# A graph network's block build and attention sums: operands moved from SBUF into PSUM, a ring of three banks, four buffers of maxima

**Profile.** The page is one execution under the profiler, slowest core; times in us unless marked ns, Lnnn a source line. Parts: engine busy times, 40 slices in busy tenths (PEclk is TensorE's granted clock), DMA queues, the critical chain, the costliest instruction groups (busy, mean ns, idle before and its releaser), DMA issues. The chain is left out here.

```text
span 16901.6 us, 153867 instructions
## 1 busy us (share of the span) xinstructions
PE 5598.7 (33%) x31198; PEld 5138.7 (30%) x31199; DVE 6588.5 (39%) x9884; ACT 4957.1 (29%) x10070; POOL 9685.1 (57%) x8608
## 2 busy tenths in 40 slices
PE   1000000000000266666630000789545445555554
PEld 0000000000000155555520000789544444355543
DVE  6802003666300466666656665430223223311212
ACT  0000001333200122222223332000266665366664
POOL 2875777888877288888840001000177776277775
PEclk9999999999999766767665555889766666665565
DMA  3345333333200244444433333558433333322224
GB/s 83 66 110 160 108 108 105 134 136 135 68 2 4 53 137 138 139 135 138 138 107 135 134 131 102 179 190 272 138 79 79 80 80 68 83 53 53 53 53 47
DMA packets 1106708, 1779.94 MB, mean 105 GB/s; under 512 B 635695, under 2 KB 762991, under 8 KB 1054229
## 3 DMA queue, kind: packets, MB, share of 16 engines
q1 hardware_dynamic: 752852, 1006.32, 18.8%
q0 software_dynamic: 281168, 503.54, 13.7%
q10 hardware_dynamic: 72432, 267.06, 4.0%
HBM read 1116.21 MB, written 658.11 MB: 105 GB/s over the span
## 5 line engine op out<-in xcount | busy, mean ns | idle before, releaser
L1373 POOL DMA_INDIRECT mean_rows<-nodes,mean_slot_index x1728 | 1634.4, 946 | 2162.9 <-DMA mean_slot_index<-top_index 1636.4
L2183 POOL DMA_INDIRECT build_rows<-gat_rows,top_src x1612 | 2226.0, 1381 | 541.5 <-issue 491.0
L807 POOL DMA_INDIRECT rec_s<-top_sorted_s,top_index x1616 | 2200.1, 1361 | 492.2 <-issue 492.2
L1373 POOL DMA_INDIRECT relate_rows<-nodes,relate_slot_index x1728 | 1633.8, 946 | 870.3 <-issue 525.6
L2252 PE MATMUL build_ps<-build_col_hot,build_row_hot 128*128 128x128 f32 x8160 | 1715.6, 389 | 1071.3 <-SPq L2159 963.0
L692 POOL DMA_INDIRECT place_rows<-gat_rows,top_src x1616 | 1715.0, 1061 | 492.7 <-issue 492.7
L2252 PEld LDWEIGHTS build_ps<-build_col_hot,build_row_hot 128*128 128x128 f32 x8160 | 1559.4, 278 | 1227.5 <-issue 1198.4
L1161 PE MATMUL carry_ps<-top_ident,top_tail 128*128 128x128 f32 x2 | 0.9, 448 | 5547.4 <-PEq L180 5547.4
L1161 PEld LDWEIGHTS carry_ps<-top_ident,top_tail 128*128 128x128 f32 x2 | 0.4, 182 | 5547.7 <-issue 5547.7
L1493 PE MATMUL mean_ps_sum<-mean_msg,mean_hot 128*128 128x192 f32 x3456 | 1079.2, 500 | 1199.0 <-ACT mean_msg L1417 1193.4
L1493 PEld LDWEIGHTS mean_ps_sum<-mean_msg,mean_hot 128*128 128x128 f32 x3456 | 1006.3, 315 | 1271.7 <-issue 1271.7
(11 more groups left out here) (399 smaller groups left out, 12052.7 us busy)
## 6 DMA issues: line engine op xcount, KB each, us to landing
spread_chunks<-blocks SPq DMA_DIRECT2D x686, 448.0 KB, 4.1
states<-attend_out SPq DMA_DIRECT2D x202, 1088.0 KB, 4.9
attend_rows<-gat_nat SPq DMA_DIRECT2D x202, 1056.0 KB, 7.2
blocks<-build_stage ACTq DMA_DIRECT2D x301, 512.0 KB
gat_nat<-place_rows ACTq DMA_DIRECT2D x202, 528.0 KB, 2.8
gat_nat<-build_rows SPq DMA_DIRECT2D x372, 198.0 KB
mean_rows<-in_edge_attr SPq DMA_DIRECT2D x864, 64.0 KB
gat_nat<-build_rows SPq DMA_DIRECT2D x124, 264.0 KB
```

Of the source, the lines that this page charges most:

```text
L807: nc.gpsimd.indirect_dma_start(k.rec_s.rearrange("p t r -> (p t) r"), At(k.index[:, col:col + 1], 0), k.sorted["s"][:, col, :], None).then ...
L1373: nc.gpsimd.indirect_dma_start(gathers[:, s, t, :], None, table, At(slot_index[:, s, t:t + 1], 0)).then_inc(gathered[s], 16)
L2183: nc.gpsimd.indirect_dma_start(rows[:, s, c, :], None, k.gat_rows, At(k.src[:, col:col + 1], 0)).then_inc(gathered[s], 16)
```

**Starting point.**

| | us |
|---|---|
| median of 3 runs | 16890.73 |
| lowest, highest | 16884.18, 16902.9 |
| the profiled execution's own time | 16903.37 |
| its span in the trace | 16901.6 |
| busy: PE, DVE, ACT, POOL | 5598.7, 6588.5, 4957.1, 9685.1 |

**Computes.**

```python
def gat_layer(h, src, dst, ew, W, al, ar, b, n_nodes):
    feat = (h @ W).reshape(n_nodes, H, Dh)
    el, er = jnp.sum(feat * al[None], axis=-1), jnp.sum(feat * ar[None], axis=-1)
    e = jax.nn.leaky_relu(el[src] + er[dst], NEG_SLOPE)
    m = jax.ops.segment_max(e, dst, num_segments=n_nodes)
    ex = jnp.exp(e - m[dst])
    s = jax.ops.segment_sum(ex, dst, num_segments=n_nodes)
    a = ex / jnp.maximum(s[dst], 1e-20) * ew[:, None]
    out = jax.ops.segment_sum(a[:, :, None] * feat[src], dst, num_segments=n_nodes)
    return jax.nn.elu(out + b.reshape(1, H, Dh)).reshape(n_nodes, H * Dh)

def _spmm(edge_val, edge_row, edge_col, x, n):
    return jax.ops.segment_sum(edge_val[:, None] * x[edge_col], edge_row, num_segments=n)
```

**Patch.** The ring has three banks of eight units (a unit holds one block), and the fourth quarter of PSUM holds the row of counts that the one-hots are compared with and a half-group buffer (`found`) of one-hots before their weights. VectorE's three operations of 1,024 elements a group become six of 512, and each has at most one operand in SBUF to read. In the attention sums `fade` and `exw` lie in PSUM, and the maxima have four buffers. The lookups of `place_and_gather` are spread between the gathers of its second half.

```diff
-RING = 4
-UNITS = RING * BANK
+RING = 3
+UNITS = 32
+SPARE = RING * BANK
...
@@ place_and_gather, GpSimd @@
-            for w in range(REAL_WIN):
-                if w >= 2:
-                    pool.wait_ge(looked, w - 1)
-                nc.gpsimd.indirect_dma_start(seen[w % 2][:], None, k.dsts, At(owner_i[:, w:w + 1], 0)
-                                             ).then_inc(sought[w % 2], 16)
             for g in range(groups // 2, groups):
+                w = g - groups // 2
+                if w < REAL_WIN:
+                    if w >= 2:
+                        pool.wait_ge(looked, w - 1)
+                    nc.gpsimd.indirect_dma_start(seen[w % 2][:], None, k.dsts, At(owner_i[:, w:w + 1], 0)
+                                                 ).then_inc(sought[w % 2], 16)
                 gather(g)
...
@@ attention_sums @@
-        best = m.sb("best", [P, 2, HEADS, CG + 1])
+        best = m.sb("best", [P, 4, HEADS, CG + 1])
-        fade = m.sb("fade", [P, R_GAT, CG + 1])
+        ps_fade = m.ps("fade", [P, 5 * 512])
+        fade = ps_fade[:, 0:R_GAT * (CG + 1)].rearrange("p (f j) -> p f j", j=CG + 1)
-        exw = m.sb("exw", [P, 2, CG, HEADS])
+        exw = m.ps("exw", [P, 2, CG, HEADS])
...
-                if g >= 2:
-                    v.wait_ge(copied, g - 1)
-                c.step(nc.vector.tensor_tensor_scan(flat(best[:, b]), flat(reset[:, b]), flat(score[:, b]), 0.0,
+                if g >= 4:
+                    v.wait_ge(copied, g - 3)
+                top = best[:, g % 4]
+                c.step(nc.vector.tensor_tensor_scan(flat(top), flat(reset[:, b]), flat(score[:, b]), 0.0,
                                                     ALU.add, ALU.max))
...
@@ plan_visits: the unit of a block is its number modulo 24, no longer modulo 32 @@
-            c.step(nc.vector.tensor_scalar(spot_i[:], at_i[:], UNITS - 1, None, ALU.bitwise_and))
-            c.step(nc.vector.tensor_copy(spot[:], spot_i[:]))
+            c.did(nc.vector.tensor_copy(at[:], at_i[:]))
+            c.step(nc.vector.tensor_scalar(spot_i[:], at_i[:], 3, None, ALU.arith_shift_right))
+            c.step(nc.vector.tensor_scalar(spot_i[:], spot_i[:], 171.0, None, ALU.mult))
+            c.step(nc.vector.tensor_scalar(spot_i[:], spot_i[:], 9, None, ALU.arith_shift_right))
+            c.step(nc.vector.scalar_tensor_tensor(spot[:], spot_i[:], -float(SPARE), at[:], ALU.mult, ALU.add))
...
@@ build_blocks, VectorE @@
+            nc.vector.tensor_copy(ps[:, SPARE, :], k.count[:]).then_inc(counted, 1)
+            v.wait_ge(counted, 1)
...
-                count = k.count[:].unsqueeze(1).broadcast_to([P, G, P])
-                nc.vector.tensor_tensor(col_hot[:, s], count, wide(owners, g, 0, G), ALU.is_equal).then_inc(owned, 1)
-                nc.vector.tensor_tensor(row_hot[:, s], count, wide(locals_, g, 0, G), ALU.is_equal)
-                v.wait_ge(owned, g + 1)
+                half = G // 2
+                count = ps[:, SPARE:SPARE + 1, :].broadcast_to([P, half, P])
+                found = ps[:, SPARE + half:SPARE + G, :]
+                if since(g, 1):
+                    v.wait_ge(marked, g)
+                    v.sem_inc(vtick, 1)
+                nc.vector.tensor_tensor(found, count, wide(owners, g, 0, half), ALU.is_equal).then_inc(owned, 1)
+                nc.vector.tensor_tensor(row_hot[:, s, 0:half], count, wide(locals_, g, 0, half), ALU.is_equal)
+                v.wait_ge(owned, g * 3 + 1)
                 v.sem_inc(vtick, 1)
-                nc.vector.tensor_tensor(col_hot[:, s], col_hot[:, s], wide(weights, g, 0, G), ALU.mult
+                nc.vector.tensor_tensor(col_hot[:, s, 0:half], found, wide(weights, g, 0, half), ALU.mult
+                                        ).then_inc(owned, 1)
+                nc.vector.tensor_tensor(row_hot[:, s, half:G], count, wide(locals_, g, half, G), ALU.is_equal)
+                v.wait_ge(owned, g * 3 + 2)
+                v.sem_inc(vtick, 1)
+                nc.vector.tensor_tensor(found, count, wide(owners, g, half, G), ALU.is_equal).then_inc(owned, 1)
+                v.wait_ge(owned, g * 3 + 3)
+                v.sem_inc(vtick, 1)
+                nc.vector.tensor_tensor(col_hot[:, s, half:G], found, wide(weights, g, half, G), ALU.mult
                                         ).then_inc(marked, 1)
```

More of the change, by code:

```diff
@@ L1042, in copy_out @@
                     act.wait_ge(stored[b], g // 2 * 16)
-                nc.scalar.copy(out[:, b, :, R_GAT:ROW].rearrange("p j h -> p h j"), best[:, b, :, 1:CG + 1])
+                nc.scalar.copy(out[:, b, :, R_GAT:ROW].rearrange("p j h -> p h j"), best[:, g % 4, :, 1:CG + 1])
                 nc.scalar.copy(out[:, b, :, 0:R_GAT].rearrange("p j f -> p f j"), work[:, b, :, 1:CG + 1]
@@ L1074, in scores @@
                 if g:
-                    c.did(nc.vector.tensor_copy(score[:, b, :, 0], best[:, 1 - b, :, CG]))
+                    c.did(nc.vector.tensor_copy(score[:, b, :, 0], best[:, (g - 1) % 4, :, CG]))
                 else:
@@ L1086, in scores @@
                     v.wait_ge(faded, g - 1)
-                c.did(nc.vector.tensor_sub(drop[:, b], best[:, b, :, 0:CG], best[:, b, :, 1:CG + 1]))
-                c.step(nc.vector.tensor_sub(under[:, b], score[:, b, :, 1:CG + 1], best[:, b, :, 1:CG + 1]))
+                c.did(nc.vector.tensor_sub(drop[:, b], top[:, :, 0:CG], top[:, :, 1:CG + 1]))
+                c.step(nc.vector.tensor_sub(under[:, b], score[:, b, :, 1:CG + 1], top[:, :, 1:CG + 1]))
                 nc.vector.scalar_tensor_tensor(gap[:, b, :, 1:CG + 1], drop[:, b], 0.0, reset[:, b, :, 1:CG + 1],
@@ L1107, in sums @@
                 v.wait_ge(faded, g + 1)
-                nc.vector.tensor_tensor_scan(flat(work[:, b]), flat(fade[:]), flat(work[:, b]), 0.0,
+                nc.vector.tensor_tensor_scan(flat(work[:, b]), flat(fade), flat(work[:, b]), 0.0,
                                              ALU.mult, ALU.add).then_inc(summed, 1)
@@ L1120, in _ @@
             c.did(nc.vector.tensor_copy(k.tail[:, 0:R_GAT], work[:, b, :, at]))
-            c.step(nc.vector.tensor_copy(k.tail[:, R_GAT:ROW], best[:, b, :, at]))
+            c.step(nc.vector.tensor_copy(k.tail[:, R_GAT:ROW], best[:, (CGROUPS - 1) % 4, :, at]))
 def attention_carry(nc, k, name):
@@ L2134, in build_blocks @@
         ps = m.ps("ps", [P, UNITS, P])
-        landed, cleared, marked, owned, zeroed, done, evicted, opened = (
-            m.sem(x) for x in ("landed", "cleared", "marked", "owned", "zeroed", "done", "evicted", "opened"))
+        landed, counted, cleared, marked, owned, zeroed, done, evicted, opened = (
+            m.sem(x) for x in ("landed", "counted", "cleared", "marked", "owned", "zeroed", "done", "evicted", "opened"))
         stored = [m.sem(f"stored{s}") for s in range(2)]
@@ L2222, in both @@
                     act.sem_inc(atick, 1)
-                nc.scalar.copy(stage[:, s].rearrange("p u f -> p (u f)"), bank(n)).then_inc(evicted, 1)
+                nc.scalar.copy(stage[:, s].rearrange("p u f -> p (u f)"), bank(n % RING)).then_inc(evicted, 1)
                 act.wait_ge(evicted, g + 1)
                 act.sem_inc(atick, 1)
-                nc.scalar.copy(bank(n), zeros[:]).then_inc(zeroed, 1)
+                nc.scalar.copy(bank(n % RING), zeros[:]).then_inc(zeroed, 1)
                 act.dma_start(k.blocks[:, bass.ds(g * BANK, BANK), :], stage[:, s]).then_inc(stored[s], 16)
[L2229 to L2235, removed]
+            period = 2 * RING
+            for g in range(period):
+                both(g, g, g // 2)
+            with act.Fori(1, BANKS // period) as i:
+                for n in range(period):
+                    both(i * period + n, n, i * RING + n // 2)
+            for g in range(BANKS // period * period, BANKS):
+                both(g, g % period, g // 2)
             for s in range(2):
```

**Outcome.** Faster: a run takes 10.4% less time than it did.

The changed kernel takes 15133.28 us (median of 4 runs, 15126.75 to 15137.85), the kernel before 16887.46 us beside it: ratio 0.896, 95% interval 0.8945 to 0.8976, so 1,754 us faster.

| stage | before | after | difference |
|---|---|---|---|
| start to the first scatter | 2759.7 | 2647.8 | -111.9 |
| first to last scatter | 2691.0 | 2053.7 | -637.3 |
| last scatter to first gather of the build | 438.6 | 435.1 | -3.5 |
| build, from the first gather to the second attention pass | 2869.0 | 2270.0 | -599.0 |
| second attention pass | 1649.2 | 1241.7 | -407.5 |

A forecast was written before the change was run, and what follows sets the result against it. GpSimd's indirect DMAs, or VectorE's wait for ScalarE, were taken to set the pace. Scatters 490, build 490, second attention 475 and lookups 126 us sum to 1,580 us, rounded down for new waits: 15,340 us, range 15,060 to 15,720.

The forecast's parts named there:

- GpSimd is held by VectorE's operations with two SBUF operands: Attention sums and build: such operations delay indirect DMAs; a scatter takes 2.05 us against 1.26 with VectorE idle, a gather 1.67.
- VectorE's small steps keep holding it, 1.5 us a group: Scatters beside the attention sums: of 6.3 us delay a group, 1.5 us stays; 4.8 us x 101 groups gains 490 us.
- The build gains because its operands move, and the halves only cost fixed time: Build: gathers unhindered by two-operand operations need 4.1 us a group; six halves add fixed costs; gain 490 us.
- A group of the build at 4.5 us: Build: a group falls from 5.47 to 4.5 us; VectorE's halves take about 4.1 us plus 0.3 us of own waits.
- The shorter ring costs little: Build: the shorter ring should cost little; no size was given.
- Four buffers take away the wait of the scan of maxima, for 475 us: Second attention pass: the 5.7 us wait for the copy-out goes; a group falls from 16.4 to 11.7 us, gaining 475 us.
- The lookups' waits of 126 us vanish: Lookups: GpSimd's waits of 67.6 and 58.8 us vanish once lookups stand between gathers, gaining 126 us.
- PSUM so slow for VectorE that the gain is lost: Build and scans: slower PSUM access costs VectorE what GpSimd gains, for 16,950 us; chance of a slower kernel 0.03.

**Why the prediction was near in its sum and wrong in some of its steps.**

The main cause: VectorE's large operations with two SBUF operands no longer hold up GpSimd's indirect DMAs, which set the pace of two stages. Beside the attention sums it was the move of one operand to PSUM that did it; in the build the change both halves the operations and moves operands, and each of the two, tried without the other, brought most of the gain. Those stages gave 637 and 599 of the 1,766 us between the two traces; the four buffers of maxima gave 407, the spread lookups 112. The prediction said 15,340 us, in a range of 15,060 to 15,720; measured were 15,133 us. Its sum is nearer than its terms: the scatters and the build were forecast 147 and 101 us too small, the second pass and the lookups 68 and 14 us too large, and that these errors partly cancel is luck.

- **GpSimd is held by VectorE's operations with two SBUF operands (said; held).** With the factors of the scan alone put back into SBUF the scatters took 373 us longer, with the weights of the product alone put back 297 us, 670 us together against the 637 that the change gained. With four buffers of maxima alone the attention pass beside the scatters shrank from 1646 to 1252 us, and the scatters still took 2712 us (2691 before). The Trainium skill, "SBUF — State Buffer", section "Who interferes with whom", says that a VectorE instruction with two SBUF inputs contends with a GpSimd instruction that reads SBUF, and one with at most one such input, outside its two-port modes, does not. The trace agrees: scatters, whose indices and data lie in SBUF, took 0.96 us beside the large operations with one SBUF operand and up to 4.74 us beside those with two.
- **VectorE's small steps keep holding it, 1.5 us a group (said, as an estimate; wrong).** This term made the scatters' gain 490 us in place of the 637 measured. Beside the changed attention pass GpSimd issued 317 scatters in 400 us, exactly as with VectorE idle, though steps of 0.2 to 0.3 us with two SBUF operands were still there. Their time was charged as if all of it held a scatter. The trace shows what they cost: of 948 scatters between 2700 and 3900 us 22 took over 1.00 us, the longest 1.05. A held scatter ended 0.70 to 0.84 us after the end of the operation that held it, and one that nothing holds takes 0.96 us anyway, so next to nothing is left to wait for behind so short a step.
- **The build gains because its operands move, and the halves only cost fixed time (said; wrong).** The gain was forecast at 490 us and came to 591 us between the first gather and VectorE's last product (2758 to 2167 us). But halving the three operations alone, with all operands in SBUF and a ring of four, brought the build from 2758 to 2101 us, below the 2167 us of the whole change. Whole operations with the counts in PSUM brought 2310 us. Either remedy removes most of the hold, and here the halves alone, in the order of before, were the better one. With the halves in the changed kernel's order and with its ring, but the operands in SBUF, the build took 2293 us, so the move to PSUM is worth 126 us within that order.
- **A group of the build at 4.5 us (said; measured 4.25).** The limit passed from GpSimd to VectorE, as the sum had it: VectorE was busy 355.72 of 400 us, and TensorE waited 601.7 us for its products. The forecast put the six halves at 4.1 us and VectorE's own waits at 0.3. The halves took 0.68 to 0.70 us each, but one began some 0.60 us after another, so six kept VectorE busy 3.8 us. Its waits for its own results, from keeping one half-group buffer of unweighted one-hots, were 112.9 and 93.8 us in 510 groups, 0.4 us a group. The gathers took 0.95 us each and no longer set the pace; there are 3.16 of them a group over the whole stage (1,612 in 510 groups), not 3.25.
- **The shorter ring costs little (said; nothing in the trace against it).** TensorE waited 16.4 us in all for SyncE's openings (963.0 before). By the code SyncE opens a group once the bank is cleared and the gathers of the group before it, not its own, have landed; so this number bounds both waits.
- **Four buffers take away the wait of the scan of maxima, for 475 us (said; right in kind, 407 us measured).** The wait fell from 485.5 us in 85 groups to 5.0 in 89, and with the four buffers alone the second pass took 1243 us, as with the whole change. The mis-sized term is the group: 11.7 us forecast, 12.3 us measured (1241.7 us over 101 groups). The forecast left 1.2 us beside VectorE's 10.5 us of work, and VectorE waited 1.5 us a group for the loaded rows alone, whose load is issued behind the copy-out and the store of an earlier group. In the first pass the same speed-up did not shorten the program, since the scatters ran on for 768 us after that pass.
- **The lookups' waits of 126 us vanish (said; 112 us measured).** Their idle time went from 126 to 15 us, all of it issue, and the first scatter came 112 us earlier.
- **PSUM so slow for VectorE that the gain is lost (the strongest way to the other side; did not come).** The scan took 4831 ns with its factors in PSUM and 4833 ns before; halves of 512 elements took 680 to 700 ns from PSUM and 684 to 715 ns from SBUF.

**What to carry to other kernels.**

Where GpSimd's DMAs set the pace, look in the timeline for single ones that last until just after a VectorE operation ends, and count that operation's SBUF operands: moving one of the two to PSUM frees GpSimd, and so may cutting the operation into shorter ones. Try the cut first, since it needs no memory: here, in the order of before, it gave the build more than the move to PSUM with its extra dependences. Then look in the timeline where in the operations the DMAs begin, since the same halves in another order left half of the gathers held. Short operations can stay as they are: those of 0.2 to 0.3 us cost the scatters next to nothing here. A wait that is removed from a chain uncovers the next one, here the load issued behind a copy, which is to be costed with the chain.

**What was not expected of the hardware.**

With the halves alone (VectorE operations of 512 elements in place of 1,024) and all operands in SBUF, GpSimd and VectorE fell into step: two gathers that are not held begin 1.25 us apart, and so does every second half (0.65 us behind a half that began together with a gather, 0.60 us behind another). Where in an operation a gather begins decides whether it is held. Of the 1,409 gathers between 6000 and 7800 us in that run, 698 began within 0.05 us of the start of a half and took at most 0.96 us; the half that began with them took 0.72 us in place of 0.68. Of the 155 that began 0.05 to 0.50 us into a half, 153 took over 1.00 us, up to 1.45, and ended 0.82 us after that half's end. The 447 that began later in a half, when under 0.20 us of it was left, took at most 1.00 us, and 105 met no operation. So 157 were held, or 11% (804 of 1,485, or 54%, in the kernel before between 6000 and 8500 us, where a held one took 1.75 us on average).

With the halves in the changed kernel's order and ring, and operands in SBUF, the step was worse: 678 of 1,367 gathers, or 50%, took over 1.00 us, and the build took 193 us more. Of those, 349 met the group's last product, ahead of which VectorE waits 0.23 us for its own result; with the halves alone all 157 met the first comparison of a group, the one ahead of which VectorE waits for TensorE. That fits a step that VectorE's waits break, but no run took these waits out by themselves, so which of the order, its waits and the ring did it stays open.
